# Copying the first 768 keys of three head groups into the replicated rows as soon as they are split

## The edit

A new step `ka` on the SyncE queue waits until three chunks are split and until the memory of `KS` is no longer read. It then sets the kind rows of `KS[0]` and copies keys 0 to 767 of groups 0, 1 and 2 (21 copies). The old steps copy keys 768 to 1600 of these three groups and all keys of group 3. There are 49 key copies in place of 28. The waits on groups 0 to 2 count twice as many copies.

```diff
+KEARLY = 3
...
-        self.after += [(13, g) for g in ([("kr", 1), ("kp", 2)], [], [("sc", 3)], [("kt", 3), ("sc", 4)],
+        self.after += [(13, g) for g in ([("kr", 1), ("kp", 2), ("ka",)], [], [("sc", 3)], [("kt", 3), ("sc", 4)],
...
+            def kind_row(half):
+                sp.dma_start(KS[half][KROWS:XROWS, :, :, :].rearrange("p g h n -> p (g h) n"),
+                             kind.unsqueeze(1).to_broadcast([2, NH // 2, NKEY])).then_inc(kind_rows, 16)
+
+            def key_copies(g, k0, k1):
+                half, r = divmod(g, 2)
+                for i, (pk, _) in enumerate(PARTS):
+                    sp.dma_start(KS[half][XD * i:XD * (i + 1), r, :, k0:k1], kp[64 * r:64 * r + 64, pk, half, k0:k1]).then_inc(ks_loaded[g], 16)
...
-                if kind_ == "krow":
+                if kind_ == "ka":
 
+                    sp.wait_ge(const_ready, 1)
                     sp.wait_ge(kind_cast, 1)
                     wait_all_read(sp, [("kv", t) for t in range(KT_TILES)])
                     wait_all_read(sp, [("ak", k) for k in range(2)])
+                    wait_all_read(sp, [("aq", k) for k in range(HQ // 2)])
+                    sp.wait_ge(k_split, KEARLY)
+                    kind_row(0)
+                    for g in range(NG - 1):
+                        key_copies(g, 0, chunk_keys(KEARLY)[0])
+                elif kind_ == "krow":
+
                     sp.wait_ge(k_split, NCH)
-                    for half in range(2):
-                        sp.dma_start(KS[half][KROWS:XROWS, :, :, :].rearrange("p g h n -> p (g h) n"),
-                                     kind.unsqueeze(1).to_broadcast([2, NH // 2, NKEY])).then_inc(kind_rows, 16)
+                    kind_row(1)
                 elif kind_ == "kd":
-
-                    g = arg[0]
-                    half, r = divmod(g, 2)
-                    for i, (pk, _) in enumerate(PARTS):
-                        sp.dma_start(KS[half][XD * i:XD * (i + 1), r, :, :], kp[64 * r:64 * r + 64, pk, half, :]).then_inc(ks_loaded[g], 16)
+                    key_copies(arg[0], chunk_keys(KEARLY)[0] if arg[0] < NG - 1 else 0, NKEY)
...
-                            sp.wait_ge(ks_loaded[g], 16 * NPART)
+                            sp.wait_ge(ks_loaded[g], 16 * NPART * (2 if g < NG - 1 else 1))
...
-                        pe.wait_ge(ks_loaded[g], 16 * NPART)
+                        pe.wait_ge(ks_loaded[g], 16 * NPART * (2 if g < NG - 1 else 1))
```

## The program it belongs to

```python
# _L0_xattn_ref, per core: x (256, 256), context (1601, 256), NH = 16 heads of 16
q     = rms_norm(linear(x, q_w, q_b), norm_q_w).reshape(B, L, NH, HD)
k     = rms_norm(linear(ctx_txt, k_w, k_b), norm_k_w).reshape(B, -1, NH, HD)
v     = linear(ctx_txt, v_w, v_b).reshape(B, -1, NH, HD)
k_img = rms_norm(linear(ctx_img, k_img_w, k_img_b), norm_k_img_w).reshape(B, -1, NH, HD)
v_img = linear(ctx_img, v_img_w, v_img_b).reshape(B, -1, NH, HD)
out   = attention(q, k, v) + attention(q, k_img, v_img)
# x = x + attn(layernorm(x)); x = x + xattn(layernorm(x), ctx); x = x + moe(layernorm(x))
```

## Where the time went without the edit

| | before |
|---|---|
| median of 3 runs | 266.37 us (265.24 to 266.45) |
| profiled execution | 266.39 us, span of its slowest core (core 4) 264.6 us |
| spans of cores 0 to 7 | 262.8, 264.4, 264.1, 261.8, 264.6, 259.1, 262.8, 259.6 us |
| PE, DVE, ACT, POOL busy | 90%, 58%, 49%, 26% of the span |
| key copies | 28 of 200.1 KB; median to landing 9.9 us (first 14), 21.8 us (other 14) |

### Profiler output for the unedited kernel

How to read it: one execution, slowest core, us unless ns; L and a number is a source line. 1 busy time by engine, 2 the same in 40 slices (tenths; PEclk the granted TensorE clock), 3 DMA queues, 4 the chain that set the end, 5 groups by cost and what they waited for, 6 DMA issues and landing times.

```text
span 264.6 us, 5729 instructions; the slowest of 8 cores (259.1 to 264.6 us)
## 1 busy us (share of the span) xinstructions
PE 237.5 (90%) x2312; PEld 173.4 (66%) x2312; DVE 153.4 (58%) x359; ACT 129.1 (49%) x255; POOL 68.7 (26%) x101
## 2 busy tenths in 40 slices
PE   1589999998889985888969999999999999999995
PEld 1167656467778863655646676666666655999995
DVE  0433238543878256389748877888888014276445
ACT  3022421375895344015644877757666851664230
POOL 6000230035042040003032991002749100019200
PEclk9999999999999999799986999999999999999999
DMA  6899891000000599999947254000033400000001
GB/s 147 216 345 254 223 264 52 1 1 0 2 0 1 105 122 121 123 121 124 128 67 229 83 159 123 2 2 0 6 119 117 126 4 0 0 2 0 2 0 40
DMA packets 18720, 22.71 MB, mean 86 GB/s; under 512 B 2339, under 2 KB 15332, under 8 KB 18694
## 3 DMA queue, kind: packets, MB, share of 16 engines
q1 hardware_dynamic: 18694, 22.35, 39.6%
HBM read 16.24 MB, written 0.26 MB: 62 GB/s over the span
## 4 chain that ended last, share of the span: by engine, by line
PE 74%; DVE 12%; issue 4%; ACT 3%; DMA 3%; POOL 1%; SPq 1%; DVEq 0%; ACTq 0%
PE psum L554 13%; PE psum L749 12%; PE psum L708 9%; PE psum L731 8%; PE psum L667 7%; PE psum L559 7%; PE psum L647 4%; DVE xmax L1109 4%; DMA X<-in_x 3%; PE psum L578 3%; PE psum L637 2%; DVE ks_wq L1070 2%; PE psum L627 1%; ACT PX L918 1%; DVE PA L1023 1%
## 5 line engine op out<-in xcount | busy, mean ns | idle before, releaser
L1109 DVE TENSOR_REDUCE xmax<-psum 128x1 f32<-128x448 f32 (+1 forms) x128 | 68.5, 570 | 22.4 <-PE psum L708 21.6
L918 ACT ACTIVATE PX<-psum 128x1024 f32<-128x1024 f32 (+1 forms) x56 | 53.7, 962 | 25.7 <-PE psum L731 25.1
L1271 POOL TENSOR_TENSOR w3p<-w,w3p 128x512 fp32r<-128x512 f32 (+1 forms) x30 | 31.8, 1096 | 29.6 <-ACT w3p L936 29.2
L749 PE MATMUL psum<-PX,Vc 128*17 128x128 f32 (+1 forms) x896 | 36.7, 281 | 3.1 <-issue 2.1
L667 PE MATMUL psum<-ks_made 128*128 128x512 f32 (+2 forms) x56 | 26.5, 632 | 4.1 <-DMA ks_made<-in_wT_v 3.6
L749 PEld LDWEIGHTS psum<-PX,Vc 128*17 128x17 f32 (+1 forms) x896 | 20.3, 98 | 14.5 <-issue 10.3
L554 PE MATMUL psum<-XT,w3p 128*128 128x256 f32 x192 | 24.2, 283 | 0.3 <-issue 0.3
L554 PEld LDWEIGHTS psum<-XT,w3p 128*128 128x128 f32 x192 | 23.4, 191 | 0.8 <-issue 0.8
L708 PE MATMUL psum<-ks_wq,QS 112*128 112x448 bf16 x64 | 20.8, 355 | 0.1
L708 PE MATMUL psum<-ks_made,QS 112*128 112x448 bf16 x64 | 18.4, 338 | 1.6 <-ACT QS L905 0.8
L559 PE MATMUL psum<-XT,ks_wq 128*128 128x256 f32 x80 | 18.7, 380 | 0.0
(11 more groups left out here) (156 smaller groups left out, 354.1 us busy)
## 6 DMA issues: line engine op xcount, KB each, us to landing
ks_made<-kp SPq DMA_DIRECT2D x14, 200.1 KB, 9.9
ks_wq<-kp SPq DMA_DIRECT2D x14, 200.1 KB, 21.8
ks_wq<-in_L_attn_Wq SPq DMA_DIRECT2D x4, 512.0 KB, 9.9
wo<-in_L_attn_Wo SPq DMA_DIRECT2D x1, 2048.0 KB, 15.5
w<-in_L_ffn_Wg SPq DMA_DIRECT2D x8, 256.0 KB, 2.8
w<-in_L_ffn_Wu SPq DMA_DIRECT2D x8, 256.0 KB, 3.1
w<-in_L_ffn_Wd SPq DMA_DIRECT2D x8, 256.0 KB, 4.1
ctxk<-in_ctx SPq DMA_DIRECT2D x1, 768.0 KB, 10.9
```

What stands on the lines that cost most here:

```text
L749: mm = pe.matmul(OBv[32 * h:32 * h + VW, v // (MIX + 1), (g % 2) * P:(g % 2 + 1) * P], Vc[0:kn, v, GH * g + h, :], PX[0:kn, s % XP_RING, k ...
L918: act.activation(PX[0:kn, s % XP_RING, 0:nt, :], psum[0:kn, b:b + nt, :], ACT.Exp, scale=float(XD) ** -0.5).then_inc(done, 1)
L1109: dve.tensor_reduce(xmax[:, ph, h, w, i:i + 1], src[:, 0:MAX_CHUNKS[c][1]], X_AXIS, ALU.max).then_inc(done, 1)
L1271: ins = pool.tensor_tensor(w3p[ex][:, 1, j, f, :], w3[:, ex % W_RAW, j, f, :], w3p[ex][:, 0, j, f, :].bitcast(F32), ALU.subtract)
```

## Measured

Change in run time: +2.1%.

The changed kernel takes 271.25 us (median of 3 runs), the kernel before on the same chips 265.81 us (4 runs); the ratio is 1.021, with a 95% interval of 1.016 to 1.026. It is slower by some 5.4 us, and the forecast of 265.4 us missed. Every median from here on leaves out the slow runs, in which one die ran longer at a lower granted clock or which lay over 1.5% above the fastest of their kernel; with the one such run of the changed kernel, of 284.83 us, its median would be 271.69 us.

What follows compares the result with a forecast made beforehand. The prediction held that PE's attention work and the wait for queries, not the key copies, bound this stretch. The maximum over cores, 266.4 us less some 0 to 2 us, gave about 265.4 us, range 262.0 to 268.5.

Steps and rivals of the forecast that it cites:

- No PE wait ends with a copy, so directly this shortens nothing: Core 4, from the third chunk's split to the copies: copies were ready in time, so earlier issue directly saves nothing.
- The copies end near 118 us, not 135 us: Key copies on the queues: 2.06 MB go from about 66 us, the other 3.5 MB end near 118 us.
- The issue bound: Early key copies from about 66 us: up to 22 us of issue at 1.04 us each, through at about 88 us.
- The remainder: Key copies left after the early 2.06 MB: the other 3.5 MB take 29 us.
- The rival that smaller packets take as long as large ones: Early copies take 36 us, not 17; maxima 8 to 12 us late, 274 to 278 us; slower overall had chance 0.20.
- The hole of PE at 135.75 us goes with the copies out of the way: PE's unnamed 2.09 us stand as copies drain, then about 2 us from clock 0.50, should not recur.
- a late instruction refill: PE's hole at 135.75 us: taken for an instruction refill late behind the saturated queues.
- Core 1 has no hole and is as late as core 4 (264.4 against 264.6 us), so the gain hardly shows: Maximum over cores: core 1, late before the copies, keeps it up; 266.4 us less some 0 to 2 us.

## Review

### Why the prediction was wrong

The main cause: the earlier copies let the first expert weights be loaded 17.6 us earlier, and GpSimd's split of them then ran during VectorE's split of the second query tile. Five VectorE instructions took 6.30 us in place of 1.92 us, PE waited 5.3 us for the maxima behind them, and on core 4, whose rows these are, its clock stood at 0.50 from 144 to 150 us. With GpSimd's first split held until that query split was done, and all 49 copies left as they were, the kernel took 263.8 us instead of 271.3 us. With eight unused GpSimd multiplications put there in the kernel before, with its copies late, it took 270.6 us against 266.2 us.

- "No PE wait ends with a copy, so directly this shortens nothing": right. In both kernels PE's first score product, which the first maxima need, waited 0.8 us for the queries and not for a copy (core 4).
- "The copies end near 118 us, not 135 us": right. The weights that wait for them were issued at 119.4 us instead of 136.9 us. The issue bound was too wide: 21 early copies took 9.86 + 4.42 = 14.3 us to issue, not 22 us. The remainder was put at 3.5 MB with 200.1 KB taken for the whole copy as if it were decimal; 28 x 204.9 kB less 2.06 MB is 3.67 MB, or 30 us in place of 29 us.
- The rival that smaller packets take as long as large ones: false. From 96 to 102 us, with the queues full, they moved 128 to 151 GB/s with the split copies, 120 to 126 GB/s before (all eight cores). The rival's own working was loose too: it had group 0 land at 117 us, 13 us after its first use at 104 us, and called that 8 to 12 us.
- "The hole of PE at 135.75 us goes with the copies out of the way": it did go, on every core, and on core 4 the half clock behind it with it. With the wait added to both kernels, the early copies gained 2.6 us (263.8 against 266.4 us). That the hole is a late instruction refill was only argued. The traces agree with it: in the kernel before, the packets of the instruction queues come when the copies drain, on core 4 the 16 KB one ends at 136.5 us and PE goes on at 137.8 us, and with early copies the same packets are through by 132 us. No run moved those packets alone, so the cause of the hole is read from their times and not shown by experiment.
- "Core 1 has no hole and is as late as core 4 (264.4 against 264.6 us), so the gain hardly shows": false. That core's lateness was of one execution: in eight others of the kernel before, core 1 spanned 260.1 to 262.9 us, and the slowest core was each time core 2, 4 or 6, which are among the four on which the hole had been seen. With the early copies and the held split the eight cores spanned 258.3 to 261.6 us, core 1 258.6 us.
- The step that failed: the sum stopped at the copies' end. It asked what waits for the copies on PE, and not what starts when they end. The weight loads wait for all four head groups, GpSimd's split waits for the weights, and the trace before had it written down: GpSimd stood 8.94 us before its first split, released by the weight DMA at 144.1 us, 1.6 us after VectorE's query split had ended at 142.5 us. Moved 8.3 us earlier (to 135.8 us), the split covers the query split whole. The strongest way to the slower side that was named, slow packets, was not the one that came.

So the change holds two effects, of opposite sign: 2.6 us gained by the early copies and 7.5 us lost to the overlap, +4.9 us together, against +5.4 us between the two medians (271.3 and 265.8 us). The changed kernel and the experiments were run at different times, and the medians of the kernel before differ by 0.4 us between them (265.8 and 266.2 us). The prediction had the first, at 0 to 2 us, and put the second at nothing.

The Trainium skill, page "SBUF — State Buffer", section "Who interferes with whom", says that VectorE and GpSimd share one pair of SBUF ports under an exclusive lock, that casts in a two-port mode need it, and so do instructions with two SBUF inputs beside a GpSimd instruction that reads SBUF, and that reductions never do. The traces agree, though the reductions are a weak test, as they read PSUM: casts of 128x256 went from 0.29 to 1.24 and 1.44 us and two-input instructions from 0.43 to 1.37 and 1.44 us, while the 96 reductions of 128x448 out of PSUM kept 620 ns in both kernels.

The same section has the one that comes second blocked for the whole of the other's instruction. That fits the lengths here: 1.0 to 1.1 us beside GpSimd multiplications of 1.0 to 1.2 us, 1.44 us beside the split. It also fits the ends: with the multiplications added, VectorE's steps ended at 142.69, 143.87 and 145.34 us, 0.14 to 0.29 us after a GpSimd instruction had ended (142.54, 143.58 and 145.20 us). GpSimd paid far less: three of its subtractions took 3.95 us instead of 3.73 us, and its cast of 128x1536 1.66 us instead of 1.46 us.

### What to carry to other kernels

When a transfer ends earlier, follow every wait that hangs on it to the engine that starts next, and look at what that engine will now run beside. A long idle time of GpSimd that ends with a DMA is a spacing that nothing in the program guards: if VectorE works from SBUF in front of it, tie the order down with a wait before moving the DMA. Here one wait on a semaphore that was already there turned a loss of 2.1% into a gain of about 1%.

### What the runs showed of the hardware

- Short VectorE instructions on SBUF grew several-fold beside GpSimd: a cast of 0.29 us became 1.44 us, five times as long. In the profile both engines count as busy and nothing is listed as a wait; the sign is a mean time per instruction that grew (VectorE: six instructions in 5.86 us).
- A PE wait of 5.3 us was followed by a clock of 0.50 from 144 to 150 us on core 4 (1.2 GHz instead of 2.4 GHz), so the wait cost more than its own length: 7.5 us between the medians with and without the overlap. An estimate from the rows of core 4: 4.4 us of stretching, and some 2.5 to 3 us for the work done at half the clock.
- From 96 to 102 us, with the queues full, the changed kernel's copies moved at 128 to 151 GB/s (rows of mostly 1.7 KB), those of the kernel before at 120 to 126 GB/s (rows of 3.2 KB), over all eight cores: smaller rows were no slower.
- Packets of the instruction queues came late while copies filled the DMA engines: on core 4 none moved from 125 to 133 us, and PE then stood 2.09 us, until 1.35 us after the 16 KB packet had ended.
